# Per-sample attention and a mixture-of-experts layer: 16 chunks of 512 tokens become 64 tiles of 128

### Which function is being tuned?

```python
# x: [32, 256, 256]; 16 heads of 16; 16 experts, one per token
def modulated_linear(x, s, aff_w, aff_b, w, b):
    style = s @ aff_w.T + aff_b
    w_mod = w[None] * style[:, None, :]
    w_mod = w_mod * rsqrt(sum(w_mod * w_mod, axis=2) + EPS)[:, :, None]
    return einsum('bni,boi->bno', x, w_mod) + b

kx = modulated_linear(x, s, k_aff_w, k_aff_b, k_w, k_b).reshape(B, N, H, D)
scores = einsum('bnhd,bnjd->bnhj', kx, kx) / sqrt(D)     # heads against heads, inside one token
out = einsum('bnhj,bnjd->bnhd', softmax(scores), kx).reshape(B, N, F)
hidden = modulated_linear(out, s, o_aff_w, o_aff_b, o_w, o_b).reshape(-1, 256)

logits = hidden @ router_w.T                             # top 1 of 16, its sigmoid scales the row
gate, up = split((hidden * score) @ gate_up_proj[expert])
routed = (up * silu(gate)) @ down_proj[expert]
shared = (silu(hidden @ shared_gate_w.T) * (hidden @ shared_up_w.T)) @ shared_down_w.T   # inner width 1024
return x + shared + routed
```

### What does the change do?

The first stage now goes over 64 tiles of 128 tokens, in periods. In period i the shared layer of tile i runs together with the attention of tile i+1 and the key projection and scores of tile i+2. The shared layer has the 128 tokens as the stationary operand: gate and up of 256 inner features stand side by side in one product of 512 columns (4 groups of inner features for a tile). Its hidden rows [128 tokens, 256] are turned by two transposes for each group, and the output product (256 columns wide) gives token rows at once. The output projection of the attention is done in plain fp32 with 128 columns in place of three terms with 512. Silu, the hidden product and both of its parts go in pieces of 256 columns where they went in pieces of 512. Residual rows are loaded and stored for each batch of 256 tokens (two buffers), with the store placed last among the transfers of the next batch. All experts are loaded by the end of the first stage. The second stage keeps its loop. TensorE's part, with the pieces of the other engines that have another shape:

```diff
-            def product(bk, hi, lo, j, f):
+            def shared_in(i, par, g):
+                if g == 0:
+                    wait(pe, "y_lo_ready", i + 1)
+                wait(pe, "hid_ready", G * i + g - 1)
                 for k in range(KT):
-                    mm(bk[:, :], hi[:, j, k, :], y_hi[:, k, :], start=(k == 0), stop=False)
-                    mm(bk[:, :], hi[:, j, k, :], y_lo[:, k, :], start=False, stop=False)
-                    last = mm(bk[:, :], lo[:, j, k, :], y_hi[:, k, :], start=False, stop=(k == KT - 1))
+                    for n, (a, w) in enumerate(((y_hi, gu_hi_w), (y_hi, gu_lo_w), (y_lo, gu_hi_w))):
+                        last = mm(ps_gu[g % 2][:, :], a[:, par, k, :], w[:, k, g, :],
+                                  start=(k == 0 and n == 0), stop=(k == KT - 1 and n == 2))
...
+            def shared_turn(i, g):
+                wait(pe, "hid_ready", G * i + g + 1)
+                wait(pe, "hid_lo_ready", G * i + g)
+                for j in range(JG):
+                    last = nc.tensor.transpose(ps_h[:, j * P:(j + 1) * P], hid[:, g % 2, j * P:(j + 1) * P], ident)
+                last.then_inc(sem("hT_done"), 1)
...
-            def shared_out(f, j):
...
-                for o, bk in ((1, ps_sh1), (0, ps_sh0)):
-                    cols = slice(o * P, (o + 1) * P)
-                    mm(bk[:, :], down_hi[:, j, cols], hid_hi[:, :], start=(j == 0), stop=False)
-                    mm(bk[:, :], down_hi[:, j, cols], hid_lo[:, :], start=False, stop=False)
-                    last = mm(bk[:, :], down_lo[:, j, cols], hid_hi[:, :], start=False, stop=(j == JT - 1))
+            def shared_out(i, g):
...
+                for j in range(JG):
+                    for n, (a, w) in enumerate(((hid_hi, down_hi), (hid_hi, down_lo), (hid_lo, down_hi))):
+                        last = mm(ps_acc[:, 0:F], a[:, g % 2, j, :], w[:, JG * g + j, :],
+                                  start=(g == 0 and j == 0 and n == 0), stop=(g == G - 1 and j == JG - 1 and n == 2))
...
-            def out_linear(it):
+            def out_linear(n):
...
                     for k in range(KT):
-                        mm(bk[:, :], wo_hi[:, k, cols], aT_hi[:, k, :], start=(k == 0), stop=False)
-                        mm(bk[:, :], wo_hi[:, k, cols], aT_lo[:, k, :], start=False, stop=False)
-                        last = mm(bk[:, :], wo_lo[:, k, cols], aT_hi[:, k, :], start=False, stop=(k == KT - 1))
+                        last = mm(ps_t[:, cols], wo[:, k, cols], aT[:, k, :], start=(k == 0), stop=(k == KT - 1))
...
-            def turn_rows(f):
...
+            def period(i, par, b, now=True, after=True, attend_on=True, project_on=True, rank_of=None):
+                n, m = i + 1, i + 2
+                if now:
+                    shared_in(i, par, 0)
+                if after:
+                    shared_turn(i - 1, G - 1)
+                if project_on:
+                    project(m, b + 1, par)
+                if attend_on:
+                    attend(n)
+                if after:
+                    shared_out(i - 1, G - 2)
+                if now:
+                    shared_in(i, par, 1)
+                    shared_turn(i, 0)
+                if attend_on:
+                    turn(n)
+                if after:
+                    shared_out(i - 1, G - 1)
+                if rank_of is not None:
+                    route_rank(rank_of)
+                if now:
+                    shared_in(i, par, 2)
+                    shared_turn(i, 1)
+                if attend_on:
+                    out_linear(n)
+                if project_on:
+                    gram(m)
+                if now:
+                    shared_out(i, 0)
+                if attend_on:
+                    route_in(n, project_on)
+                if now:
+                    shared_in(i, par, 3)
+                    shared_turn(i, 2)
+                    shared_out(i, 1)
...
+            def silus(i, g):
...
+                nc.scalar.activation(silu[:, g % 2, :], ps_gu[g % 2][:, 0:F], ACT.Silu)\
...
+            def hid_high(i, g):
...
+                nc.scalar.activation(hid_hi[:, g % 2, :, :].rearrange("p j t -> p (j t)"), ps_h[:, 0:JG * P], ACT.Copy)\
...
+            def hidden(i, g):
...
+                v.tensor_tensor(hid[:, g % 2, :], ps_gu[g % 2][:, F:2 * F], silu[:, g % 2, :], ALU.mult)\
```

More of the change, by code:

```diff
@@ L27 @@
 JT = SF // P
+G = SF // F
+JG = JT // G
 NMOD = 6
@@ L275, in load_slots, with load_demod @@
                 sp.dma_start(idx[:, u:u + 1], slot_table[bass.ds(at, P), :]).then_inc(sem(f"idx_in{u}"), 16)
[L277 to L285, removed]
+            def load_demod(b):
+                wait(sp, "wkb_ready", b)
+                sp.dma_start(demod_b, demod_rows[bass.ds(b, 1), :].partition_broadcast(P))\
+                    .then_inc(sem("demod_in"), 16)
@@ new lines, in load_xt, with load_base, store_base @@
+            def load_xt(b):
+                wait(sp, "proj_done", BT * b)
+                sp.dma_start(xt[:, :, :], xT[bass.ds(b, 1), :, :, :].rearrange("a p k t -> p (a k) t"))\
+                    .then_inc(sem("xt_in"), 16)
+            def load_base(b, par):
+                wait(sp, "base_out", 16 * (b - 1))
+                sp.dma_start(base[:, par, :, :], x[bass.ds(b * BT, BT), :, :].rearrange("t p f -> p t f"))\
+                    .then_inc(sem("residual_in"), 16)
+            def store_base(b, par):
+                wait(sp, "base_ready", BT * (b + 1))
+                sp.dma_start(rows[bass.ds(b * SEQ, SEQ), F:2 * F].rearrange("(t p) f -> p t f", p=P),
+                             base[:, par, :, :]).then_inc(sem("base_out"), 16)
@@ new lines, in store_ys, with load_wide @@
+            def store_ys(b, par):
+                wait(sp, "ys_ready", BT * (b + 1))
+                for table in (rows[bass.ds(b * SEQ, SEQ), 0:F], y_rows[bass.ds(b * SEQ, SEQ), :]):
+                    sp.dma_start(table.rearrange("(t p) f -> p t f", p=P), ys[:, par, :, :])\
+                        .then_inc(sem("ys_out"), 16)
+            def load_wide(e):
+                sp.dma_start(e_gu[:, bass.ds(e, 1), :, :].rearrange("p e k f -> p (e k) f"),
+                             gate_up[bass.ds(e, 1), :, :].rearrange("e (k p) f -> p (e k) f", p=P))\
@@ L291, in load_deep @@
                     .then_inc(sem("expert_in"), 16)
[L293 to L326, removed]
-                    load_slots_first()
-                    sp.wait_ge(sem("up_done"), JT * (NCHUNK - 1) + 6)
-                    load_wide(EXPERTS - 1, 0, 1)
-                    load_deep(EXPERTS - 2)
-                    sp.wait_ge(sem("up_done"), JT * NCHUNK)
-                    load_wide(EXPERTS - 1, 1, 2)
-                    load_deep(EXPERTS - 1)
-                if ffn_on:
-                    wait(sp, "base_ready", 2 * it)
-                    sp.dma_start(rows[bass.ds((it - 1) * CHUNK, CHUNK), F:2 * F].rearrange("(t p) f -> p t f", p=P),
-                                 base[:, :, :]).then_inc(sem("base_out"), 16)
@@ L339, in _, with chunk @@
-            chunk(0, True, False, True, True, True)
+            def chunk(c, first_chunk=False, before_end=False, last_chunk=False):
+                for par in range(CB):
+                    b = CB * c + par
+                    load_base(b, par)
+                    if par == 0:
+                        load_wide(c)
+                    else:
+                        load_deep(c)
+                    if not last_chunk:
+                        load_xt(b + 2)
+                    store_ys(b, par)
+                    if not (last_chunk or (before_end and par == CB - 1)):
+                        load_demod(b + 3)
+                    if not (first_chunk and par == 0):
+                        store_base(b - 1, 1 - par)
@@ L340, in _ @@
+            load_demod(1)
+            load_xt(1)
+            load_demod(2)
             sp.wait_ge(sem("filled"), 64)
-            chunk(1, True, True, True, True, True)
+            chunk(0, first_chunk=True)
             sp.wait_ge(sem("weights_lo"), 3 * SPLITS)
-            sp.wait_ge(sem("wo_lo_ready"), 1)
-            with sp.Fori(2, EXPERTS - LATE_DOWN) as it:
-                chunk(it, True, True, True, True, True)
-            for it in range(EXPERTS - LATE_DOWN, NCHUNK):
-                chunk(it, True, True, it < NCHUNK - 1, it < EXPERTS - LATE_GU, False)
@@ L348, in _ @@
-            chunk(NCHUNK, False, True, False)
+            with sp.Fori(1, NCHUNK - 2) as c:
+                chunk(c)
+            chunk(NCHUNK - 2, before_end=True)
+            chunk(NCHUNK - 1, last_chunk=True)
+            sp.wait_ge(sem("list_ready"), 2)
+            sp.wait_ge(sem("slots_out"), 16 * TILES * NCHUNK)
+            for u in range(LEAD):
+                load_slots(0, u)
+            store_base(BATCH - 1, 1)
             for u in range(LEAD, UNROLL):
@@ L365, in weight_low @@
                 js = slice(n * JT // SPLITS, (n + 1) * JT // SPLITS)
```

(251 more changed lines are left out.)

572 lines of the change are left out of this document (201 added, 371 removed).

### Where does the old version spend its time?

The page is one execution under the profiler, slowest core; times in us unless marked ns, Lnnn a source line. Parts: engine busy times, 40 slices in busy tenths (PEclk is TensorE's granted clock), DMA queues, the critical chain, the costliest instruction groups (busy, mean ns, idle before and its releaser), DMA issues.

```text
span 1436.0 us, 51817 instructions
## 1 busy us (share of the span) xinstructions
PE 1212.7 (84%) x20920; PEld 966.8 (67%) x20921; DVE 994.9 (69%) x2033; ACT 681.7 (47%) x1145; POOL 265.0 (18%) x252
## 2 busy tenths in 40 slices
PE   2587888787979898888888897989797997999996
PEld 1466667666757676667766675767576776788875
DVE  5865756766766766676776675767576776788885
ACT  2143535453535454545453544444444545666663
POOL 4010101000000010101010101010101017777775
PEclk9787989898989998989998999999898999999999
DMA  4111212121212121212121202021201044444442
GB/s 162 55 39 39 67 40 68 39 69 39 69 39 68 40 69 39 69 39 69 40 68 39 69 32 68 32 68 32 68 18 61 3 96 126 124 138 143 143 134 59
DMA packets 74994, 96.23 MB, mean 67 GB/s; under 512 B 19708, under 2 KB 58912, under 8 KB 74788
## 3 DMA queue, kind: packets, MB, share of 16 engines
q1 hardware_dynamic: 62388, 63.57, 13.9%
q0 software_dynamic: 12400, 29.42, 6.9%
HBM read 58.76 MB, written 36.29 MB: 66 GB/s over the span
## 4 chain that ended last, share of the span: by engine, by line
PE 71%; issue 15%; DVE 5%; DMA 5%; POOL 2%; SPq 1%; ACT 0%; another core or an unknown queue 0%; POOLq 0%; ACTq 0%; DVEq 0%
PE bank L548 9%; PE bank L549 8%; PE bank L550 8%; PE bank L501 6%; PE bank L515 6%; PE bank L573 5%; PE bank L487 4%; PE bank L575 4%; PE bank L574 4%; PE bank L703 4%; PE bank L716 2%; PE bank L598 2%; DMA out_rows<-sb_arena,sb_idx 2%; DMA sb_idx<-slot_table 2%; PE bank L529 1%
## 5 line engine op out<-in xcount | busy, mean ns | idle before, releaser
L383 POOL DMA_INDIRECT slot_table<-sb_tokid,sb_slot x64 | 63.0, 984 | 1066.1 <-DVE sb_slot L1137 989.0
L802 ACT ACTIVATE sb_hid_hi<-sb_arena 128x512 fp32r<-128x512 f32 x128 | 80.9, 632 | 225.5 <-PE bank L575 211.5
L1072 DVE TENSOR_TENSOR sb_arena<-bank,sb_silu 128x512 f32<-128x512 f32 x128 | 88.3, 690 | 112.8 <-PE bank L550 110.2
L501 PE MATMUL bank<-sb_arena 32*16 32x32 f32 x8192 | 97.4, 196 | 68.5 <-issue 57.5
L501 PEld LDWEIGHTS bank<-sb_arena 32*16 32x16 f32 x8192 | 82.4, 94 | 99.2 <-issue 97.9
L762 ACT ACTIVATE sb_arena<-sb_arena 128x512 f32<-128x512 f32 x64 | 40.4, 631 | 224.6 <-DVE sb_arena L1020 218.6
L1077 DVE TENSOR_TENSOR sb_hid_lo<-sb_arena,sb_hid_hi 128x512 fp32r<-128x512 f32 x128 | 86.0, 672 | 79.7 <-ACT sb_hid_hi L802 79.6
L515 PEld LDWEIGHTS bank<-sb_arena 32*16 32x16 f32 x8192 | 78.9, 92 | 66.5 <-issue 66.0
L515 PE MATMUL bank<-sb_arena 32*16 32x32 f32 x8192 | 90.2, 194 | 38.1 <-issue 37.2
L797 ACT ACTIVATE sb_silu<-bank 128x512 f32<-128x512 f32 x128 | 76.5, 598 | 96.7 <-PE bank L550 80.8
L548 PE MATMUL bank<-sb_y_hi,sb_gate_hi 128*128 128x512 f32 x256 | 119.8, 468 | 0.2 <-DVE sb_y_lo L1064 0.2
(11 more groups left out here) (155 smaller groups left out, 2785.2 us busy)
## 6 DMA issues: line engine op xcount, KB each, us to landing
sb_arena<-in_xT SPq DMA_DIRECT2D x16, 512.0 KB, 3.4
sb_base<-in_x SPq DMA_DIRECT2D x16, 512.0 KB, 4.1
routed_rows<-sb_ys SPq DMA_DIRECT2D x16, 512.0 KB, 5.1
y_rows<-sb_ys SPq DMA_DIRECT2D x16, 512.0 KB, 6.4
routed_rows<-sb_base SPq DMA_DIRECT2D x16, 512.0 KB, 3.0
sb_e_gu<-in_gate_up SPq DMA_DIRECT2D x15, 512.0 KB, 4.5
sb_e_down<-in_down SPq DMA_DIRECT2D x16, 256.0 KB, 5.6
sb_demod_b<-demod_rows SPq DMA_DIRECT2D x15, 256.0 KB, 4.9
```

Source lines behind the costliest of these rows:

```text
L501: last = mm(ps_s[32 * q:32 * q + HEADS, 32 * pr:32 * pr + 32], keysum[32 * q:32 * q + 32, HEADS * pr:HEADS * (pr + 1)], keyT[32 * q:32 * q ...
L1072: v.tensor_tensor(hid[:, :], ps_up[:, :], silu[:, :], ALU.mult).then_inc(sem("hid_ready"), 1)
```

### How long did it take before?

| | before |
|---|---|
| median of 3 runs | 1433.19 us (1429.46 to 1442.18) |
| span of the profiled execution | 1436.0 us |
| TensorE busy | 1212.7 us (84%) |
| VectorE busy | 994.9 us (69%) |
| ScalarE busy | 681.7 us (47%) |
| GpSimd busy | 265.0 us (18%) |
| chain of waits, by engine | PE 71%, issue 15%, DVE 5%, DMA 5%, POOL 2% |

### What was expected?

TensorE was taken to bound the first stage: shared layer starting at about 52 us, 64 tiles of 17.4 us (1114 us) less 5, 10 more for the handover and about 241 for the second stage give 1412 us, range 1350 to 1490.

### Faster or slower?

Run time went down by 4.0%.

The changed kernel takes 1380.3 us (median of 4 runs, 1377.6 to 1383.5) where the kernel before takes 1431.3 (median of 4, 1429.4 to 1442.2): a ratio on record of 0.960, 95% interval 0.953 to 0.967 (the quotient of the two medians alone is 0.964). Ratios leave out runs in a slower state of the chip.

What follows compares the result with a forecast made beforehand.

Steps and rivals of the forecast that it cites:

- The step that failed: First stage, TensorE: evenly spread narrow products and waits with a group's work ahead remove 1.9 us a tile of gaps and slow clock.
- The rival that I named: First stage: gaps return every period with narrow products' instructions, 1.5 us paid in full, about 1510 us; slower by over 1%: 0.32.
- What the tile order costs: First stage, TensorE: the change adds 1.5 us of work a tile.
- 0.8 for transposes: Shared layer, TensorE: eight transposes a tile for two, at 0.13 us each, add 0.8 us.
- 0.5 for half-width output products: Shared layer, TensorE: output products of half the width, twice as many, add an estimated 0.5 us a tile.
- 0.2 for the output projection: Attention, TensorE: the output projection in plain fp32 adds 0.2 us a tile.
- The shared layer began: Front of first stage: shared layer starts after attention of two steps, not a whole chunk, at about 52 us instead of 80.6.
- From its first to its last product: Shared layer in the first stage: 64 tiles of 17.4 us, 1114 us, less 5 for the last two, which lack attention.
- The handover to the second stage: Between the stages: the list is ready only at the end, which costs 10 us more.
- The second stage: After the handover: the second stage, unchanged, takes about 241 us.

### Why was the prediction right, and where its reason failed?

The direction and the range (1350 to 1490 us) held; the forecast of 1412 us was 32 us too high, so it saw a gain of 21 us from 1433 where 51 were measured.

**The main cause.** The net gain comes from TensorE's loop body being halved, from four tiles to two, so that its instructions are no longer brought from memory in every round. With the body put back to four tiles, and the order of all products kept, the kernel took 1450.4 us instead of 1380.3, a ratio of 1.016 to the kernel before instead of 0.960; the instruction queue moved 68 blocks in 400 us where it moves none in the changed kernel (67 in the kernel before), and a tile took 17.8 us instead of 16.8. Without the short body there is no gain at all.

How this adds up: summed from the distances between starts at full clock, TensorE's products of a tile take 13.6 us in the kernel before and 14.6 in the changed one. What is left of the tile's time is gaps and slow clock: 4.2 us before (17.8 less 13.6), 3.2 with the new order in the body of four tiles (17.8 less 14.6), 2.2 with the new order in the short body (16.8 less 14.6). So the new order saves 1.0 us and adds 1.0 us of work, which comes to nothing, and the short body saves another 1.0 us, which is the gain.

**The step that failed.** I wrote that 1.9 us a tile of gaps and slow clock would go because the narrow products stand evenly between the wide ones and each wait has work ahead of it. By the sum above 2.0 us went, but that the amount fits is luck: about half of it went with the order, and the other half only with the short body, which the forecast does not mention. TensorE's idle time shows it: it fell from 2.6 to 1.1 us a tile, and with the body of four tiles put back, where the spread was the same, TensorE idled 2.2 us a tile (48.7 us in 400, at 17.8 us a tile). The gaps of before named no producer, and the same page had 190 instruction transfers, 3.1 MB, against 31 after; I read "issue" (a wait for nothing that the profile shows) as bursts of narrow work and did not ask why an engine stops with nothing to wait for. The rival that I named, that the gaps come with the instructions of the narrow products and return in every period, had the cause nearly right: they come with instructions, but only when the body is too long to be kept. I priced it at 1510 us, which adds 1.5 us of work to a tile that has already lost its gaps; by its own words a tile would take 17.8 and 1.5 us, and the sum gives 1534. With the transfers put back it was 1450. What came with the new order and not with the short body is mostly the clock: with the transfers back it stayed at 0.97, against 0.91 in the kernel before. Which part of the order does that was not tried.

**What the tile order costs.** This is the term that was mis-sized. I took 1.5 us of added TensorE work a tile: 0.8 for transposes, 0.5 for half-width output products, 0.2 for the output projection. By the distances between starts it is 1.0 us: 0.7 for the transposes, 0.2 for the output products, 0.3 for the projection, and 0.2 for the key projection, which I had left out, less 0.4 that gate and up, the router product and the attention's own transposes take less. I had priced a transpose at 0.13 us, an eighth of the 1.04 us that eight of them are on record as busy; from start to start they took 0.79 us, 0.10 each.

With half of the attention products left out of both kernels neither brings instructions in its loop; there the old order takes 14.4 us a tile and 1242.0 us in all, the new one 15.3 and 1296.5. So where nothing is fetched the new order is the slower one, by 0.9 us a tile, about its added work. That comparison has less attention work than the full kernels, whose old order was not tried in a short body. With both at four tiles a body, the full kernels showed the new order no faster: the ratio of 1.016 above.

**The other terms.** The shared layer began at 47.5 us, where I took 52 (83.0 before). From its first to its last product I took 1109 us (64 tiles of 17.4, less 5), 4 more than the 1104.9 of before; it took 1073.0. That is the miss: 36 us, or 0.6 us a tile, of which 0.5 is added work that did not come. The handover to the second stage grew by 9.6 us (7.8 to 17.4) where I took 10 for the list of routed tiles that is ready only at the end; but my sum holds only the 10 and not the 7.8 that were there already, so it had this stretch 7.4 us too short. The second stage took 237.9 us where I took 241.

### What carries over to other kernels?

Where a busy engine stops for "issue", with no producer named, count the transfers of the instruction queue in that stretch; if they come in every round of a loop, halve the body with the order kept, or double it, and see what the time does. Many small products make a body long: here they were four fifths of it. Not every "issue" gap is of this kind: the kernel before with half of its attention products kept 15 us of them in 400 us without one transfer. Ask what a new order is worth apart from the body that it comes in: here the order alone won nothing (ratio 1.016 with the body of four tiles), and with a body half as long it won 4%. And when such a kernel is then tuned, a body unrolled once more can give all of it back.

### What did the runs show of the hardware that I had not expected?

- TensorE's loops with bodies of about 1330 and 1450 records (matmuls and weight loads) brought no instructions in 500 to 900 us; those of about 1630, 2472 and 2660 brought 9, 12 and 12 blocks of 16 KB a round, and the one of 2660 cost 1.0 us a tile against the same order in a body of 1330. The Trainium skill (Runtime: NRT & Kernel Launch, Instruction fetch mechanics) calls the cost of crossing a block mostly hidden. By the queue's share (1.4% of 16 engines over 400 us, 68 transfers) 12 transfers took about 16 us, an estimate, and the round of four tiles became 4 us longer, so the larger part is hidden here too; the rest is 6% of the round.
- What the transfers cost depends on what surrounds them: 1.0 us a tile with all the narrow products (12 transfers for four tiles) and 0.35 us with half of them (9 transfers), so 0.34 and 0.16 us a transfer.
